# Graph network of four layers on one core: the loads, table stores and clearing of its set-up rearranged

### What does this kernel compute?

```python
# layer 0, message passing
msg_in   = concat(x[src], x[tgt], edge_attr)              # 128 + 128 + 64
messages = relu(msg_in @ W1 + b1) @ W2 + b2
agg      = segment_sum(messages, tgt) / max(count, 1)
updated  = relu(concat(x, agg) @ U1 + c1) @ U2 + c2
x        = layernorm(x + layernorm(x + updated) * gamma + beta)
# layers 1 to 3: attention over the same edges
#   (softmax of leaky_relu(a_s[src] + a_d[dst]) within each target, weighted sum of h[src]),
#   residual, norm; batch norm over the nodes in layer 3
```

### What does the change do?

The loads of W1, x and b1 are issued by SyncE, the others by ScalarE's queue. The pieces of x are cut at blocks 0, 1, 4 and 8 instead of 0, 3, 6 and 9. What SyncE issues after x is the indices and edge features of two chunks and then the stores of the first rows. The loads of `dst_rows` and the stores of the tables are split into rows 0 to 111 and 112 to 123. VectorE's work on `t_dst` goes behind the first rows. In layer 0 chunk one (index 0) is processed before the wait for the stored tables and the clearing of `acc`.

```diff
--- before.py
+++ after.py
@@ -302,9 +302,11 @@
 
         block = ctx.enter_context(nc.Block())
 
-        N_LOADS = 13 + len(COL) + len(REP)
+
+        CHUNK_ROWS = [slice(0, CH // 16 * 16), slice(CH // 16 * 16, CH)]
+        N_LOADS = 15 + len(COL) + len(REP)
         N_BUILT = 10
-        XP = [0, 3, 6, 9, NS]
+        XP = [0, 1, 4, 8, NS]
         STEP_TABLES, STEP_ATT = 11, 12
 
 
@@ -350,23 +352,15 @@
 
         @block.sync
         def _(sp):
-            n_in = [0]
-
-            def load(dst, src, s=loaded):
-                sp.dma_start(dst, src).then_inc(s, 16)
-                n_in[0] += s is loaded
-
+
+            for h in range(2):
+                sp.dma_start(w1[:, h, :], A["L0_gnn_W1"][h * P:(h + 1) * P, :]).then_inc(first_loaded, 16)
             for k in range(4):
                 d = slice(XP[k] * BLK, XP[k + 1] * BLK)
-                load(xT[:, d], A["x_cols"][:, d], x_loaded[k])
+                sp.dma_start(xT[:, d], A["x_cols"][:, d]).then_inc(x_loaded[k], 16)
                 if k == 0:
-                    for h in range(2):
-                        load(w1[:, h, :], A["L0_gnn_W1"][h * P:(h + 1) * P, :], first_loaded)
-                    load(b1rep, A["L0_gnn_b1"].rearrange("(o n) -> o n", o=1).to_broadcast([P, P]), first_loaded)
-                    load(t_dst, A["dst_cols"], first_loaded)
-            load(t_int, A["dst_rows"])
-            for counter in counters:
-                sp.sem_inc(counter, 1)
+                    sp.dma_start(b1rep, A["L0_gnn_b1"].rearrange("(o n) -> o n", o=1)
+                                 .to_broadcast([P, P])).then_inc(first_loaded, 16)
 
             def load_indices(l, c, b):
                 sp.dma_start(idx[:, b, :], A["src"][bass.ds(c, 1), :, :]
@@ -381,27 +375,8 @@
             for b in range(2):
                 load_indices(0, b, b)
                 load_edge_features(b, b)
-            for h in range(2):
-                load(w1e[h * ED:(h + 1) * ED, :], A["L0_gnn_W1"][2 * P:2 * P + ED, :])
-            load(w2t, A["L0_gnn_W2T"])
-            for h in range(2):
-                load(u1[:, h, :], A["L0_gnn_U1"][h * P:(h + 1) * P, :])
-            load(u2[:, :], A["L0_gnn_U2"])
-            load(wsk[:, :], A["L1_gnn_skip_W"])
-            for k, name in enumerate(("L1_gnn_WT", "L2_gnn_W_srcT", "L2_gnn_W_dstT", "L3_gnn_WT")):
-                load(wT[:, k, :], A[name])
-            for name, k in COL.items():
-                load(cols[:, k:k + 1], A[name].rearrange("(p o) -> p o", o=1))
-            for k, name in enumerate(REP):
-                load(reps[:, k, :], A[name].rearrange("(o n) -> o n", o=1).to_broadcast([P, P]))
-            load(t_skip, A["L1_gnn_skip_b"].rearrange("(o n) -> o n", o=1).to_broadcast([P, P]))
-            assert n_in[0] == N_LOADS, n_in
-            sp.wait_ge(cleared, 1)
-            for k, name in enumerate(("L1_gnn_W", "L2_gnn_W_val", "L3_gnn_W")):
-                load(wext[:, k, 0:MW].rearrange("p (h f) -> p h f", h=H)[:, :, 0:F],
-                     A[name].rearrange("p (h f) -> p h f", h=H), spread_in)
-            load(t_bias[:, 1, 0:MW].rearrange("p (h f) -> p h f", h=H)[:, :, 0:F],
-                 A["L2_gnn_b_val"].rearrange("(o h f) -> o h f", o=1, h=H), spread_in)
+            for counter in counters:
+                sp.sem_inc(counter, 1)
 
             def store_first(s):
                 sp.wait_ge(row0_ready, s + 1)
@@ -414,9 +389,11 @@
 
             sp.wait_ge(step, STEP_TABLES)
             for m in range(3):
-                sp.dma_start(marks_all.rearrange("(c k) (m n) -> m c k n", k=K, m=3)[m],
-                             t_marks[:, m, :].rearrange("c (k n) -> c k n", k=K)).then_inc(tables_in, 16)
-            sp.dma_start(joins_all, t_join).then_inc(tables_in, 16)
+                for d in CHUNK_ROWS:
+                    sp.dma_start(marks_all.rearrange("(c k) (m n) -> m c k n", k=K, m=3)[m, d],
+                                 t_marks[d, m, :].rearrange("c (k n) -> c k n", k=K)).then_inc(tables_in, 16)
+            for d in CHUNK_ROWS:
+                sp.dma_start(joins_all[d], t_join[d]).then_inc(tables_in, 16)
 
             def load_marks(l, c, b):
                 sp.dma_start(marks[0:JH, b, :], marks_all[bass.ds(c * K, K), :].unsqueeze(0)
@@ -472,7 +449,7 @@
             def node_stage(l):
                 sp.wait_ge(added[GR - 1], past(l, CH - 1))
                 if l == 0:
-                    sp.wait_ge(tables_in, 64)
+                    sp.wait_ge(tables_in, 16 * 8)
                 else:
                     for r in range(3):
                         sp.wait_ge(xnew_stored[r], 16 * len(range(r, NS * l, 3)))
@@ -648,7 +625,7 @@
             mm = nc.tensor.matmul
 
 
-            pe.wait_ge(first_loaded, 16 * 4)
+            pe.wait_ge(first_loaded, 16 * 3)
             for s in range(NS):
                 if s in XP:
                     pe.wait_ge(x_loaded[XP.index(s)], 16)
@@ -918,6 +895,37 @@
             def copy(dst, src):
                 return nc.scalar.activation(dst, src, ACT.Copy)
 
+            n_in = [0]
+
+            def load(dst, src, s=loaded):
+                act.dma_start(dst, src).then_inc(s, 16)
+                n_in[0] += s is loaded
+
+            load(t_dst, A["dst_cols"])
+            for d in CHUNK_ROWS:
+                load(t_int[d], A["dst_rows"][d])
+            for h in range(2):
+                load(w1e[h * ED:(h + 1) * ED, :], A["L0_gnn_W1"][2 * P:2 * P + ED, :])
+            load(w2t, A["L0_gnn_W2T"])
+            for h in range(2):
+                load(u1[:, h, :], A["L0_gnn_U1"][h * P:(h + 1) * P, :])
+            load(u2[:, :], A["L0_gnn_U2"])
+            load(wsk[:, :], A["L1_gnn_skip_W"])
+            for k, name in enumerate(("L1_gnn_WT", "L2_gnn_W_srcT", "L2_gnn_W_dstT", "L3_gnn_WT")):
+                load(wT[:, k, :], A[name])
+            for name, k in COL.items():
+                load(cols[:, k:k + 1], A[name].rearrange("(p o) -> p o", o=1))
+            for k, name in enumerate(REP):
+                load(reps[:, k, :], A[name].rearrange("(o n) -> o n", o=1).to_broadcast([P, P]))
+            load(t_skip, A["L1_gnn_skip_b"].rearrange("(o n) -> o n", o=1).to_broadcast([P, P]))
+            assert n_in[0] == N_LOADS, n_in
+            act.wait_ge(cleared, 1)
+            for k, name in enumerate(("L1_gnn_W", "L2_gnn_W_val", "L3_gnn_W")):
+                load(wext[:, k, 0:MW].rearrange("p (h f) -> p h f", h=H)[:, :, 0:F],
+                     A[name].rearrange("p (h f) -> p h f", h=H), spread_in)
+            load(t_bias[:, 1, 0:MW].rearrange("p (h f) -> p h f", h=H)[:, :, 0:F],
+                 A["L2_gnn_b_val"].rearrange("(o h f) -> o h f", o=1, h=H), spread_in)
+
 
             for k in range(NBLK // 4 + 1):
                 act.wait_ge(btab_out, k + 1)
@@ -1139,13 +1147,6 @@
                 ins.then_inc(step, 1)
                 dve.wait_ge(step, done[0])
 
-
-            dve.wait_ge(first_loaded, 16 * 4)
-            link(ts(jtab[0:1, :].rearrange("p (c g) -> p c g", c=CH),
-                    t_dst[0:1, :].rearrange("p (c k) -> p c k", c=CH)[:, :, 0:K:2], 6, None, ALU.arith_shift_right))
-            link(ts(t_dst, t_dst, P - 1, None, ALU.bitwise_and))
-            link(nc.vector.tensor_copy(rel[:, :], t_dst))
-
             def first_rows(s):
                 dve.wait_ge(row0_out, s + 1)
                 if s >= 4:
@@ -1153,8 +1154,16 @@
                 tt(rowsof(scratch[:, (s % 4) * BLK:(s % 4 + 1) * BLK]), rowsof(ps[:, s % 2, :]),
                    b1rep.unsqueeze(1).to_broadcast([P, Q, P]), ALU.add).then_inc(row0_ready, 1)
 
+            dve.wait_ge(first_loaded, 16 * 3)
             for s in range(NS):
                 first_rows(s)
+
+            dve.wait_ge(loaded, 16 * N_LOADS)
+            link(ts(jtab[0:1, :].rearrange("p (c g) -> p c g", c=CH),
+                    t_dst[0:1, :].rearrange("p (c k) -> p c k", c=CH)[:, :, 0:K:2], 6, None, ALU.arith_shift_right))
+            link(ts(t_dst, t_dst, P - 1, None, ALU.bitwise_and))
+            link(nc.vector.tensor_copy(rel[:, :], t_dst))
+
             def make_membership(l, c, b):
                 r = rel[:, bass.ds(c * K, K)].unsqueeze(2).to_broadcast([P, K, P])
                 w = ps_iota.unsqueeze(1).to_broadcast([P, K, P])
@@ -1564,7 +1573,6 @@
                     nc.vector.memset(ps_run, -BIG).then_inc(row_clear, 1)
                     dve.wait_ge(row_clear, 2 * l)
                 if l == 0:
-                    dve.wait_ge(loaded, 16 * N_LOADS)
                     tables()
                     late_setup()
                     assert done[0] == STEP_ATT, done
@@ -1572,7 +1580,6 @@
 
                     for k in range(4):
                         dve.wait_ge(row0_stored[k], 16 * len(range(k, NS, 4)))
-                    dve.wait_ge(tables_in, 64)
                     link(nc.vector.memset(msg[:, :, :, P:P + 1], 1.0))
                     dve.wait_ge(built, N_BUILT)
                     dve.wait_ge(btab_ready, NBLK // 4 + 1)
@@ -1581,9 +1588,14 @@
```

(7 more changed lines are left out.)

### Where does the old version spend its time?

The page is one execution under the profiler, slowest core; times in us unless marked ns, Lnnn a source line. Parts: engine busy times, 40 slices in busy tenths (PEclk is TensorE's granted clock), DMA queues, the critical chain, the costliest instruction groups (busy, mean ns, idle before and its releaser), DMA issues.

```text
span 8856.7 us, 139305 instructions
## 1 busy us (share of the span) xinstructions
PE 6966.1 (79%) x41611; PEld 5845.8 (66%) x41612; DVE 5009.7 (57%) x12625; ACT 2082.7 (24%) x7255; POOL 6268.2 (71%) x6594
## 2 busy tenths in 40 slices
PE   6999999999777777777767777777775777777775
PEld 4777777777566666666656666666664666666664
DVE  3333333334766666666676666666657666666666
ACT  2222222222422222222232222222222222222222
POOL 4777767776677777777747777777765777777774
PEclk7989988999887887887858888888887888888887
DMA  3323322332222222222222222222222222222221
GB/s 97 78 74 79 80 71 75 80 78 72 76 67 66 66 67 67 67 66 67 64 79 69 69 69 69 69 69 69 69 62 74 69 69 69 69 69 69 69 70 50
DMA packets 425473, 625.68 MB, mean 71 GB/s; under 512 B 189634, under 2 KB 305617, under 8 KB 425293
## 3 DMA queue, kind: packets, MB, share of 16 engines
q0 software_dynamic: 206336, 462.61, 21.5%
q1 hardware_dynamic: 219086, 162.49, 7.1%
HBM read 598.03 MB, written 26.58 MB: 71 GB/s over the span
## 4 chain that ended last, share of the span: by engine, by line
PE 42%; POOL 23%; issue 15%; DVE 12%; DVEq 4%; DMA 2%; SPq 1%; ACT 1%; POOLq 0%; ACTq 0%
POOL G L561 22%; PE ps L707 12%; PE ps L754 8%; PE ps L729 8%; PE ps L724 7%; DVEq L1216 3%; PE ps L697 3%; DVE msg L1335 2%; DVE acc L1242 2%; DMA G<-rows,idx 1%; PE ps L775 1%; DVE acc L1232 1%; DVE shared L1289 1%; DVE shared L1297 1%; PE ps L785 1%
## 5 line engine op out<-in xcount | busy, mean ns | idle before, releaser
L561 POOL DMA_INDIRECT G<-rows,idx x6448 | 6126.8, 950 | 2219.4 <-issue 1907.7
L1162 DVE TENSOR_TENSOR memb<-rel,ps 128x1664 f32<-128x1664 f32 x496 | 936.4, 1888 | 1861.6 <-PE ps L707 1861.3
L707 PE MATMUL ps<-msg,memb 128*128 128x136 f32 (+2 forms) x12896 | 1755.3, 297 | 125.4 <-DVE msg L1335 123.6
L707 PEld LDWEIGHTS ps<-msg,memb 128*128 128x128 f32 x12896 | 1677.1, 205 | 153.7 <-issue 77.5
L754 PE MATMUL ps<-membT,shared 128*104 128x128 f32 x9672 | 1728.7, 350 | 2.2 <-ACT membT L919 2.2
L754 PEld LDWEIGHTS ps<-membT,shared 128*104 128x104 f32 x9672 | 1560.8, 230 | 25.8 <-issue 3.0
L697 PE MATMUL ps<-ident,memb 128*128 128x128 f32 x6448 | 1081.7, 309 | 467.8 <-DVE memb L1162 425.7
L1242 DVE TENSOR_TENSOR acc<-acc,ps 128x136 f32 (+2 forms) x3472 | 1023.0, 295 | 425.6 <-DVE acc L1242 346.1
L697 PEld LDWEIGHTS ps<-ident,memb 128*128 128x128 f32 x6448 | 786.3, 154 | 686.1 <-issue 363.9
L919 ACT ACTIVATE membT<-ps 128x512 f32<-128x512 f32 x1984 | 954.2, 505 | 74.9 <-PE ps L697 63.6
L1335 DVE TENSOR_TENSOR msg<-G,ps 128x1768 f32<-128x1768 f32 x372 | 742.6, 1996 | 197.3 <-PE ps L785 193.9
(11 more groups left out here) (180 smaller groups left out, 4621.3 us busy)
## 6 DMA issues: line engine op xcount, KB each, us to landing
G<-rows,idx POOLq DMA_INDIRECT x6448
shared<-marks_all SPq DMA_DIRECT2D x372, 156.0 KB
shared<-in_edge_attr SPq DMA_DIRECT2D x124, 256.0 KB
shared<-in_edge_attr SPq DMA_DIRECT2D x124, 160.0 KB
rows<-msg SPq DMA_DIRECT2D x36, 288.0 KB, 2.8
idx<-in_src SPq DMA_DIRECT2D x496, 6.5 KB
xrows<-msg SPq DMA_DIRECT2D x24, 256.0 KB, 2.2
memb<-xrows SPq DMA_DIRECT2D x24, 256.0 KB, 3.1
```

What stands on the lines that cost most here:

```text
L561: nc.gpsimd.indirect_dma_start(G[:, b, t, 0:rows[l].shape[1]], None, rows[l], bass.IndirectOffsetOnAxis(idx[:, b, t:t + 1], 0)).then_inc(g ...
L707: last = mm(ps_sum[k // 2][:, 0:width], memb[:, b, k * P:(k + 1) * P], msg[:, b, k, 0:width], start=k % 2 == 0, stop=k % 2 == 1 or k == K - 1)
L1162: tt(memb[:, b, :].rearrange("p (k n) -> p k n", k=K), r, w, ALU.is_equal).then_inc(memb_ready, 1)
```

### How long did it take before?

| what | value |
|---|---|
| median of 3 runs | 8825.83 us |
| lowest and highest | 8808.49, 8867.62 us |
| the profiled execution's own time | 8858.47 us |
| its span | 8856.7 us |
| its granted TensorE clock, mean | 0.839 |
| busy in the span: PE, POOL, DVE, ACT | 79%, 71%, 57%, 24% |

### What was predicted before the run?

The set-up's three successive waits (first rows, table stores, clearing) were taken to delay layer 0's loop; entering it at 97 to 105 us against 140.72 gains 36 to 44 us, so 8825.83 less 38 gives 8788 us, between 8752 and 8826.

### Faster or slower?

Change in run time: -0.37%.

| | kernel before | changed kernel |
|---|---|---|
| median | 8834.99 us (14 runs) | 8801.97 us (14 runs) |
| lowest and highest | 8808.49, 8867.62 us | 8780.21, 8842.62 us |
| profiled execution's own time, its span | 8858.47, 8856.7 us | 8798.97, 8797.2 us |
| mean granted clock of TensorE | 0.839 | 0.842 |
| busy: PE, POOL, DVE, ACT | 79%, 71%, 57%, 24% | 79%, 71%, 57%, 24% |

The ratio is 0.9963, with a 95% interval of 0.9949 to 0.9976: 33 us less, between 21 and 45. The time after lies 14 us over the forecast of 8788 us and inside its range; 9 of these 14 us are in the time before, whose median over 14 runs is 8834.99 us where the forecast started from 8825.83.

The account below looks back on a forecast made before the run.

Parts of the forecast that it names:

- forecast gain of 38 us: Whole kernel: 38 us taken off the median of 8825.83 us, from a loop of layer 0 entered 36 to 44 us earlier.
- the loop was to be entered 36 to 44 us earlier: Layer 0: clearing ends between 97 and 105 us, where VectorE enters its second chunk, against 140.72 us before.
- The first rows were to be stored by about 30 us: Set-up: small loads on ScalarE's queue let stores follow the products, ending VectorE's 30.73 us idle; stored by about 30 us.
- the table work was then to wait only for the last small load, at 35 us: Set-up: table work, begun at 59.15 us before, starts after that load; with 3 us for targets, tables ready near 50.
- The stores in pieces of 112 and 12 rows were to take 25 to 39 us: Set-up: table stores, about 39 us before, take 25 to 39 us in pieces and end at 75 to 90 us.
- ScalarE's copies were to end near 65 us and chunk one near 85: Set-up: ScalarE's copies of 21.11 us begin once its loads are issued; chunk one, counted at 12.4 us, ends near 85.
- The clearing was to come behind the stores and hide chunk one in their shadow: Ahead of layer 0's loop: chunk one runs during the stores; the 12.07 us clearing follows them, ending between 97 and 105 us.

### Why was the prediction right, and which of its steps missed?

The kernel became 33 us faster (0.9963, between 21 and 45 us) because the loop of layer 0 starts earlier. VectorE builds one membership matrix per chunk of edges; the third, with which it enters the loop, begins at 114.14 us in place of 140.72 (26.6 us earlier), and the fourth at 133.16 in place of 163.72 (30.6 us earlier). The main cause is that the wait for the stored tables no longer bounds the start: these stores took about 15 us in place of 39.7. With their split put into the kernel before alone, the kernel already took 8812.62 us against 8841.28 (0.9976, 7 to 36 us less); with the loads moved but whole stores waited for ahead of chunk one as before, it took as long as the kernel before (0.9999). That a shift ahead of the loop comes through about one for one is shown by the changed kernel with five further clearings: its fourth membership came 43.2 us later than in the kernel before, and it took 42 us more (1.0047, 29 to 54 us).

The direction and the place of the gain were right, and the forecast gain of 38 us lies inside the measured interval. Part of that is luck. In the forecast's own terms the loop was to be entered 36 to 44 us earlier, and the trace shows 26.6 us. Four steps inside the sum were off and partly cancelled:

- **The first rows were to be stored by about 30 us, and the table work was then to wait only for the last small load, at 35 us.** They were stored by 45.6 us, when GpSimd's gathers began, and VectorE waited for no load. The stores did follow the products from 14.12 us on, but the first rows pass through a ring of four buffers, and the ring now had to wait for stores that ran beside the loads: the first of them took 10.8 us from issue to landing, while the DMA share was 1.03 between 10 and 20 us and 0.89 between 20 and 30; in the kernel before, the first store took 2.2 us. VectorE waited 6.79 and 5.77 us for buffers. So VectorE began to build the tables at 45.06 us, not at 38, and had them ready near 56.6, not 50.
- **The stores in pieces of 112 and 12 rows were to take 25 to 39 us.** Mis-sized: they took about 15 us. With the split put into the kernel before alone, they went from 39.7 to 15.1 us beside the same kind of gathers. The cause is the number of rows in a transfer, not the number of transfers: cut at 62 and 62 rows instead, the same eight transfers took 71.7 us. While they ran without gathers, whole stores of 124 rows kept the 16 DMA engines 0.28 busy at 86 GB/s, and halves of 62 rows 0.14 at 43 GB/s. The packets of the queue with the stores occupied 0.227 x 16 engines x 41 us = 149 engine-us before, which is 37 us on four engines, and 0.629 x 16 x 16 = 161 engine-us after, where 16 were to be had. The Trainium skill, page DMA: Bandwidth & Descriptors, section Why a DMA increments its semaphore by 16 and not by 1, states that such a transfer runs on the largest number of engines up to 16 that divides its outermost sizes; by that 124 rows get 4, 112 get 16 and 62 get 2. The measured lengths of 39.7, about 15 and 71.7 us agree.
- **ScalarE's copies were to end near 65 us and chunk one near 85.** The copies ended at 63.2 us, but chunk one at 98.57. This was the step with the wrong mechanism: it counted 12.4 us for chunk one in the kernel before, from the end of the clearing on. There TensorE did its turns and a part of its products for chunk one while VectorE cleared: it was busy 10.25 us of the clearing's 12. From its first membership on (111.46 us) chunk one took 26 us, clearing included. Without the clearing beside it, it took 28 us, from 70.73 to 98.57 us, and all of its TensorE work stood on the path, at half the clock (granted 0.50 between 70 and 90 us). Pairs of products that began 0.42 us apart at full clock began 0.72 us apart there. Another 7 us, from 63.2 to 70.28, went to small products of TensorE and VectorE's copies of them, for which the forecast had no term.
- **The clearing was to come behind the stores and hide chunk one in their shadow.** It came behind chunk one, since the stores had landed at about 71 us. There was nothing left to hide: with the clearing put back ahead of chunk one, the fourth membership came 12.6 us earlier still (120.56 us), and the kernel took 8791.49 us (0.9951, between 0.9932 and 0.9969). The timed runs alone do not tell it from the changed kernel.

What each part is worth follows from the times at which VectorE's third and fourth memberships begin, read from one trace of each kernel:

| kernel | third, us (against before) | fourth, us (against before) | timed, ratio with interval |
|---|---|---|---|
| before | 140.72 | 163.72 | |
| loads moved only | 127.89 (-12.8) | 143.44 (-20.3) | 0.9999 [0.9986, 1.0012] |
| stores split only | 119.61 (-21.1) | 134.64 (-29.1) | 0.9976 [0.9959, 0.9992] |
| loads moved, clearing behind chunk one | 113.44 (-27.3) | 132.58 (-31.1) | 0.9968 [0.9951, 0.9986] |
| all three, the changed kernel | 114.14 (-26.6) | 133.16 (-30.6) | 0.9963 [0.9949, 0.9976] |
| loads moved, stores split | 105.53 (-35.2) | 120.56 (-43.2) | 0.9951 [0.9932, 0.9969] |

The split and the new place of the clearing are substitutes: both take the stores' wait off the path. By the fourth membership, beside the moved loads the split is worth 23 us alone, the new place 11, and the two together are worth 10, as the new place also lays TensorE's part of chunk one bare.

In the kernel before, the chunk between the third and the fourth membership took 23.0 us at a granted clock of 0.63, where the kernels with the loads moved only and with the stores split only took 15.6 and 15.0 us at 1.00. That is why the fourth column gives them some 8 us more than the third. Between kernels of different order the third is not quite a like point: with the clearing behind chunk one, TensorE has more of its work done by then (61 products are left up to the fourth, 91 to 93 in the other order). Which column is the truer one stays open, as the timed runs fit both but for one row.

That row stays open too. With the loads moved and nothing else, the traces gain 13 or 20 us and the timed runs none beyond their interval, 12 us less to 11 us more. So how much of the 33 us belongs to the moved loads is shown by the traces alone, and the timed runs speak against as much as 20.

### What carries over to other kernels?

When several parts of a change attack one wait, test them one by one: here two were substitutes, and the kernel whose loop started earliest had only one of them. Before a step is moved out from between two others, look at what the other engines do beside it; the clearing looked like 12 us of pure path and was covering 10 us of TensorE's work. And look at the number of rows of every large transfer: here a cut of 124 rows at 112 gained 7 to 36 us alone, and loads moved to another queue nothing beyond the noise.

### What did the hardware show that was not expected?

- With stores of 124 rows in pieces of 512 bytes under way, the DMA share was 0.35 to 0.39 (70 to 110 us of the kernel before), and with those of 112 rows 0.98 (60 to 70 us of the changed kernel): 104 to 110 GB/s against 274, gathers included in all.
- TensorE stayed at half its clock through some 20 us of nearly gapless work: between 77 and 98 us of the changed kernel it was busy 20.98 of 21 us, and the granted clock was 0.50. The table of stretches (its columns: the stretch, its length, the busy time of PE, PEld, DVE, ACT and POOL, the granted clock, the DMA share and GB/s):

```profile
...
60.00:70.00 10.00, 6.43 (x28) 3.92 (x26) 1.03 (x5) 3.13 (x8) 7.56 (x9) 0.69 0.98 274
70.00:90.00 20.00, 16.09 (x52) 11.87 (x53) 5.71 (x7) 3.17 (x7) 9.25 (x10) 0.50 0.16 40
...
```

- The pairs of products in TensorE's timeline of the same kernel, first in chunk one and then from 103 us on, tell the same by their distance, 0.72 and 0.42 us:

```profile
...
83.53 0.79 PE L706 MATMUL ps<-w1e,shared 64*128 64x128 f32 x2
84.25 0.80 PE L701 MATMUL ps<-shared,membT 128*128 x2
...
103.44 0.49 PE L701 MATMUL ps<-shared,membT 128*128 x2
103.86 0.48 PE L706 MATMUL ps<-w1e,shared 64*128 64x128 f32 x2
...
```

- The same load of an attention weight (64 KB, in runs of 16 elements) held ScalarE's queue for 8.32 us in the changed kernel and SyncE's for 5.37 us in the kernel before, where most of the small loads took 0.43 to 0.5 us to issue. Two such loads right before it took 0.61 and 0.74 us in the changed kernel and 0.61 and 0.67 in the one before, so neither its size nor its shape alone explains the time; its cause wasn't tried.
- Six clearings in a row, of one instruction each, were 3.07 us apart, while most linked instructions of VectorE follow one another within 0.2 us. What fills these pauses wasn't tried.
